# Criss-cross attention on eight cores: the values stored pixel by pixel, with all four channel chunks together

### Which function is being tuned?

```python
q = einsum('nchw,oc->nohw', x, wq) + bq[None, :, None, None]   # k and v likewise
e_row = einsum('ncyx,ncyi->niyx', q, k)
e_col = einsum('ncyx,ncix->niyx', q, k)          # its diagonal is set to -1e30
attn = softmax(concatenate([e_row, e_col], axis=1), axis=1)
a_row, a_col = attn[:, :w], attn[:, w:]
out = einsum('niyx,ncyi->ncyx', a_row, v) + einsum('niyx,ncix->ncyx', a_col, v)
return gamma * out + x
```

### What does the change do?

In memory the values lay by chunk, then pixel, then 512 B (the two halves of 128 channels); they now lie by pixel, with 2 KB for all four chunks. A store or load of 128 pixels is 128 packets of 2 KB instead of 512 of 512 B. A column tile is 4 columns of all four chunks, 96 packets of 8 KB, instead of 8 columns of one chunk, 96 packets of 4 KB; there are 24 of them, of 768 KB each, in five slots instead of eleven. The products go block by block, four chunks each, instead of by pairs of blocks. Before the last row block is finished two tiles can be asked for, where six could.

```diff
-CS = 11
+CS = 5
 STEPS = CH * NB
-WIDE = 2
-TILES = STEPS // WIDE
-PAIR = CH * WIDE
...
-        v_dram = nc.dram_tensor("v_dram", (CH, PX, 2 * P), F16, kind="Internal").ap()
+        v_dram = nc.dram_tensor("v_dram", (PX, CH * 2 * P), F16, kind="Internal").ap()
...
-        v_cols = v_dram.rearrange("g (y x) e -> g y x e", x=S)
+        v_cols = v_dram.rearrange("(y x) e -> y (x e)", x=S)
...
-        COL_T = WIDE * L * 2 * P * 2
-        slots = [addr(t) for t in (wv_hi, wv_lo)] + [RING + k * COL_T for k in (5, 0, 1, 2, 3, 4, 6, 7, 8)]
+        COL_T = L * CH * 2 * P * 2
+        slots = [addr(wv_hi)] + [RING + i * COL_T for i in range(CS - 1)]
-        col_tile = [at(f"col_tile{i}", [S, WIDE * L, 2, P], F16, a) for i, a in enumerate(slots)]
+        col_tile = [at(f"col_tile{i}", [S, L, CH, 2, P], F16, a) for i, a in enumerate(slots)]
...
# store_v (load_v takes the same two forms the other way round)
-                sp.dma_start(v_dram[:, b * BL + j * P:b * BL + (j + 1) * P, :].rearrange("g p e -> p g e"),
-                             v_tile[tile_slot(q)][:, :, :, :].rearrange("p g h c -> p g (h c)"))\
+                sp.dma_start(v_dram[b * BL + j * P:b * BL + (j + 1) * P, :],
+                             v_tile[tile_slot(q)][:, :, :, :].rearrange("p g h c -> p (g h c)"))\
...
             def load_col_tile(t):
-                j, g = divmod(t, CH)
                 if t >= CS:
-                    sp.wait_ge(s_cavg, WIDE * (t - CS + 1))
-                sp.dma_start(col_tile[t % CS][:, :, :, :].rearrange("p l h c -> p l (h c)"),
-                             v_cols[g, :, j * WIDE * L:(j + 1) * WIDE * L, :]).then_inc(s_cin[t % CS], 16)
+                    sp.wait_ge(s_cavg, CH * (t - CS + 1))
+                sp.dma_start(col_tile[t % CS][:, :, :, :, :].rearrange("p l g h c -> p (l g h c)"),
+                             v_cols[:, t * L * CH * 2 * P:(t + 1) * L * CH * 2 * P]).then_inc(s_cin[t % CS], 16)
...
-            for t in range(3):
-                load_col_tile(t)
+            load_col_tile(0)
             sp.wait_ge(s_rw, NB)
             load_col_exp(3)
-            sp.wait_ge(s_ravg, CH * (NB - 2))
-            load_col_tile(3)
             sp.wait_ge(s_ravg, CH * (NB - 1))
-            load_col_tile(4)
-            load_col_tile(5)
+            load_col_tile(1)
             sp.wait_ge(s_ravg, CH * NB)
-            for t in range(6, TILES):
+            for t in range(2, NB):
                 load_col_tile(t)
...
# ScalarE: the store of chunk g waits for
-                act.wait_ge(s_ckept, STEPS - PAIR + WIDE * (g + 1))
+                act.wait_ge(s_ckept, STEPS - CH + g + 1)
...
# TensorE and VectorE, the order of the steps
-                pair, g, part = t // PAIR, t % PAIR // WIDE, t % WIDE
-                j = WIDE * pair + part
+                j, g = divmod(t, CH)
...
-                if part == 0:
-                    wide = t // WIDE
-                    pe.wait_ge(s_cin[wide % CS], 16 * (wide // CS + 1))
+                    pe.wait_ge(s_cin[j % CS], 16 * (j // CS + 1))
...
-                if g < 2 and part == 0 and pair + 1 < NB // WIDE:
-                    turn_col_weights(WIDE * (pair + 1) + g)
+                if g == 0 and j + 2 < NB:
+                    turn_col_weights(j + 2)
```

More of the change, by code:

```diff
@@ L222, in criss_cross @@
         colw = [at(f"colw{i}", [S, 2, BL], F16, COLW_AT + i * BLOCK) for i in range(CW)]
-        COL_T = WIDE * L * 2 * P * 2
-        slots = [addr(t) for t in (wv_hi, wv_lo)] + [RING + k * COL_T for k in (5, 0, 1, 2, 3, 4, 6, 7, 8)]
-        assert len(slots) == CS and RING + 9 * COL_T <= exp_slots[3]
-        col_tile = [at(f"col_tile{i}", [S, WIDE * L, 2, P], F16, a) for i, a in enumerate(slots)]
+        COL_T = L * CH * 2 * P * 2
+        assert addr(wv_lo) == addr(wv_hi) + COL_T // 2
+        slots = [addr(wv_hi)] + [RING + i * COL_T for i in range(CS - 1)]
+        assert RING + (CS - 1) * COL_T <= exp_slots[3]
+        col_tile = [at(f"col_tile{i}", [S, L, CH, 2, P], F16, a) for i, a in enumerate(slots)]
         def by_line(ps):
@@ L416, in load_v @@
                     sp.wait_ge(s_ravg, CH * (b - 2))
-                sp.dma_start(v_tile[slot][:, :, :, :].rearrange("p g h c -> p g (h c)"),
-                             v_dram[:, b * BL + j * P:b * BL + (j + 1) * P, :].rearrange("g p e -> p g e"))\
+                sp.dma_start(v_tile[slot][:, :, :, :].rearrange("p g h c -> p (g h c)"),
+                             v_dram[b * BL + j * P:b * BL + (j + 1) * P, :])\
                     .then_inc(s_vin[slot], 16)
@@ L672, in col_weights_hi @@
                 if i >= CW:
-                    act.wait_ge(s_cavg, PAIR * ((i - CW) // WIDE + 1))
+                    act.wait_ge(s_cavg, CH * (i - CW + 1))
                 act.activation(colw[i % CW][:, 0, :], cw_ps[i % 2], ACT.Copy, scale=g_col[:, 0:1]).then_inc(s_cwhi, 1)
@@ L1043, in _ @@
                     .then_inc(s_ckept, 1)
-                if g < 2 and part and pair + 1 < NB // WIDE:
-                    col_weights_lo(WIDE * (pair + 1) + g)
+                if g == 0 and j + 2 < NB:
+                    col_weights_lo(j + 2)
         @block.tensor
@@ L1240, in _ @@
                     pe.wait_ge(s_cwlo, j + 1)
-                if part == 0:
-                    wide = t // WIDE
-                    pe.wait_ge(s_cin[wide % CS], 16 * (wide // CS + 1))
-                v = col_tile[t // WIDE % CS][:, part * L:(part + 1) * L, :, :]
+                    pe.wait_ge(s_cin[j % CS], 16 * (j // CS + 1))
                 for r in range(L):
                     for i, (half, a) in enumerate(((0, 0), (0, 1), (1, 0))):
-                        last = pe.matmul(c_ps[t % CB][:, r * S:(r + 1) * S], v[:, r, half, :],
+                        last = pe.matmul(c_ps[t % CB][:, r * S:(r + 1) * S], col_tile[j % CS][:, r, g, half, :],
                                          colw[j % CW][:, a, r * S:(r + 1) * S], start=i == 0, stop=i == 2)
                 last.then_inc(s_cavg, 1)
-                if g < 2 and part == 0 and pair + 1 < NB // WIDE:
-                    turn_col_weights(WIDE * (pair + 1) + g)
+                if g == 0 and j + 2 < NB:
+                    turn_col_weights(j + 2)
 def kernel(**inputs):
```

### What does the profiler show before the change?

How to read it: one execution, slowest core, us unless ns; L and a number is a source line. 1 busy time by engine, 2 the same in 40 slices (tenths; PEclk the granted TensorE clock), 3 DMA queues, 4 the chain that set the end, 5 groups by cost and what they waited for, 6 DMA issues and landing times.

```text
span 542.6 us, 10410 instructions; the slowest of 8 cores (537.1 to 542.6 us)
## 1 busy us (share of the span) xinstructions
PE 444.8 (82%) x3903; PEld 295.7 (54%) x3903; DVE 381.8 (70%) x690; ACT 261.9 (48%) x620; POOL 94.3 (17%) x138
## 2 busy tenths in 40 slices
PE   1689999999989999998899999999888699771000
PEld 0245454554544555553577777777888689771000
DVE  4888999999868888886577677766678687861000
ACT  2357777777765666663566666666631121100000
POOL 1011222222242222201111111111122212100000
PEclk9989999999999999998999999999898987876555
DMA  8438676776544787775598988889999999969998
GB/s 217 158 105 234 197 234 206 220 223 198 169 140 139 215 214 224 223 212 158 152 259 206 237 225 220 206 222 232 253 263 263 270 271 253 252 174 357 346 356 296
DMA packets 120962, 122.06 MB, mean 225 GB/s; under 512 B 6736, under 2 KB 112720, under 8 KB 120912
## 3 DMA queue, kind: packets, MB, share of 16 engines
q1 hardware_dynamic: 89664, 76.65, 52.1%
q10 hardware_dynamic: 31248, 44.75, 27.5%
HBM read 76.55 MB, written 44.83 MB: 224 GB/s over the span
## 4 chain that ended last, share of the span: by engine, by line
PE 60%; DVE 10%; DMA 9%; ACT 5%; issue 2%; SPq 2%; ACTq 1%; POOL 0%; DVEq 0%
PE bank L1081 27%; PE pair L1202 11%; PE pair L1066 10%; DMA col_tile<-v_dram 6%; PE pair L1247 5%; PE pair L1100 3%; ACT col_exp L720 2%; DVE xl_mid L804 2%; PE pair L1177 2%; DVE planes L1041 2%; DMA col_in<-col_exp_dram 2%; ACT xh_mid L611 1%; DVE stats L943 1%; DMA planes<-in_x 1%; PE bank L1247 1%
## 5 line engine op out<-in xcount | busy, mean ns | idle before, releaser
L1202 PE MATMUL pair<-roww,v_tile 128*128 128x192 f16 x864 | 77.2, 249 | 3.3 <-DMA v_tile<-v_dram 2.7
L1202 PEld LDWEIGHTS pair<-roww,v_tile 128*128 128x128 f16 x864 | 73.1, 99 | 8.9 <-DVE roww L1003 2.4
L817 DVE SCALAR_TENSOR_TENSOR v_tile<-bank,v_tile 128x512 f16<-128x512 f32 x72 | 49.2, 684 | 29.2 <-ACT v_tile L656 28.6
L1247 PE MATMUL pair<-colw,col_tile 96*128 96x96 f16 x960 | 57.6, 226 | 11.2 <-issue 6.3
L656 ACT ACTIVATE v_tile<-bank 128x512 f16<-128x512 f32 x72 | 42.5, 591 | 43.6 <-PE bank L1081 42.4
L1247 PEld LDWEIGHTS pair<-colw,col_tile 96*128 96x128 f16 x960 | 53.6, 110 | 12.8 <-DVE planes L1041 7.6
L1016 DVE SCALAR_TENSOR_TENSOR planes<-pair,u_row,planes 128x384 f32<-128x384 f32 x96 | 55.2, 613 | 6.3 <-PE pair L1202 3.7
L1041 DVE SCALAR_TENSOR_TENSOR planes<-pair,u_col,planes 128x384 f32<-128x384 f32 x80 | 46.8, 611 | 17.1 <-PE pair L1247 16.8
L629 ACT ACTIVATE planes<-planes,gbv 128x384 f32<-128x384 f32 x96 | 50.9, 604 | 0.0
L604 ACT ACTIVATE xh<-planes,sc_tab 128x1536 f16<-128x1536 f32 x24 | 37.8, 1576 | 25.6 <-DVE sc_tab L792 25.4
L797 DVE SCALAR_TENSOR_TENSOR xl<-planes,sc_tab,xh 128x768 f16<-128x768 f32 x48 | 46.6, 1010 | 0.7 <-ACT xh L604 0.7
(11 more groups left out here) (145 smaller groups left out, 828.1 us busy)
## 6 DMA issues: line engine op xcount, KB each, us to landing
v_dram<-v_tile SPq DMA_DIRECT2D x72, 256.0 KB, 3.7
col_tile<-v_dram SPq DMA_DIRECT2D x48, 384.0 KB, 15.6
out<-planes ACTq DMA_DIRECT2D x24, 768.0 KB, 17.3
planes<-in_x ACTq DMA_DIRECT2D x40, 384.0 KB, 4.1
v_tile<-v_dram SPq DMA_DIRECT2D x52, 256.0 KB, 5.7
planes<-in_x SPq DMA_DIRECT2D x32, 384.0 KB, 5.5
x_mid<-in_x ACTq DMA_DIRECT2D x28, 256.0 KB, 4.6
row_exp_dram<-row_st SPq DMA_DIRECT2D x24, 144.0 KB, 3.2
```

What stands on the lines that cost most here:

```text
L817: dve.scalar_tensor_tensor(out=v_tile[tile_slot(q)][:, :, 1, :], in0=v_ps[q % 2].rearrange("p (g c) -> p g c", g=CH), scalar=1.0 / P_SCALE ...
L1202: last = pe.matmul(into[:, j * S:(j + 2) * S], v[:, g, half, :], roww[b % 2][:, a, 2 * j:2 * j + 2, :].rearrange("p s n -> p (s n)"), star ...
L1247: last = pe.matmul(c_ps[t % CB][:, r * S:(r + 1) * S], v[:, r, half, :], colw[j % CW][:, a, r * S:(r + 1) * S], start=i == 0, stop=i == 2)
```

### What were the times without the change?

| | before |
|---|---|
| time, median of three runs | 543.88 us (543.55 to 545.31) |
| the profiled execution, its time | 544.43 us |
| its span on the slowest core | 542.6 us (cores: 537.1 to 542.6) |
| TensorE busy | 444.8 us (82%) |
| VectorE busy | 381.8 us (70%) |
| ScalarE busy | 261.9 us (48%) |
| DMA, all queues | 122.06 MB in 120,962 packets, mean 225 GB/s |
| 256 KB store of values, issue to landing | 3.7 us (72 of them) |
| 256 KB load of values for the rows | 5.7 us (52) |
| 384 KB load of a column tile | 15.6 us (48) |
| first product of the column stage, last product | 402.6 us, 490.3 us |

### What was predicted before the run?

TensorE was taken to bound the kernel up to about 400 us, then reading the values back. The terms 543.9 - 2 + 1.5 - 0.5 gave 543 us, 8 times in 10 between 535 and 550.

### What happened to the run time?

Change in run time: +1.4%.

The change made the kernel slower: 552.87 us (median of 4, 552.02 to 553.89) against 544.60 us, a ratio of 1.0141 with a 95% interval of 1.0116 to 1.0166.

A forecast was written before the change was run, and what follows sets the result against it.

The forecast's parts named there:

- The step that failed: Column stage: price goes by bytes (62.7 and 62.4 engine-us per MB), so 8 KB packets read at the same 263 GB/s.
- The rival I named: Column stage: 8 KB reads, 192 KB apart, lose 3%, adding 2 us; with other losses 549 us; slower had chance 0.35.
- Row stage: Row products: TensorE's waits for row values, 2.7 us, may shrink by about 2 us.
- Seam: Before the last row block: two tiles instead of six asked for, 3 us, about half hidden, so 1.5 us lost.
- End: Output stores: first chunk complete four steps before the products end instead of seven, its last load last; 0.5 us gained.

### Why was the prediction wrong?

I forecast 543.0 us, about no change, in a range of 535 to 550; it was 552.9, slower by 1.41% (1.0141, 1.0116 to 1.0166).

**Main cause.** One transfer of a column tile now brings 768 KB, 8 KB for each of 96 partitions, where it brought 384 KB, 4 KB for each, and the reads fell from 265.5 to 240.8 GB/s (means over eight cores, 420 to 465 us) in a stage that is bound by them. The tiles and the weights read beside them are 18.9 + 3.5 = 22.4 MB; that is 84.4 us at the old rate and 93.1 at the new (a part is read ahead of the first product), and the stretch from the first to the last column product went from 84.1 to 91.2 us. With each tile cut into two transfers of two columns, so 4 KB for each partition, and nothing else undone, the rate was 265.9 GB/s and the stretch 84.0 us: the 7.1 us came back. Whether the bytes for each partition or the size of the transfer counts is not shown: over 96 partitions the two change together.

**The step that failed: "The price goes by bytes, so I expect 8 KB packets to read at the same 263 GB/s".** I took two prices on SyncE's queue, 62.7 engine-us per MB (busy time summed over the 16 DMA engines) in the row stretch, 310 to 380 us, and 62.4 in the column stretch, 415 to 470 us, and read from their equality that the shape of a transfer does not count. The two stretches differed in more than the packets: 512 B packets and 2 KB for each partition in one, 4 KB for both in the other, and stores among the row transfers. The change pulled the prices apart, to 52.1 and 67.6. In the row stretch a megabyte got cheaper as the packets of values went from 512 B to 2 KB. In the column stretch the rate fell as one transfer put more into each of the 96 partitions: 288.5 GB/s for 2 KB, 265.5 to 265.9 for 4 KB, 240.8 to 244.5 for 8 KB. Packet length did next to nothing there: 8 KB for each partition in packets of 2 KB, by padding each pixel, read at 244.5.

**The rival I named had the right end and the wrong size, and the distance in it was no cause.** I gave the slower side as reads of 8 KB, 192 KB apart, that lose 3%. They lost 9%. The distance has no part that shows: with the rows 196 KB apart the rate was 241.6 GB/s. The Trainium skill, page DMA: Bandwidth & Descriptors, section Latency and other measured facts, tells of rates that halve as the row pitch grows to 4 MiB and come back with 4 KiB of padding; here, at 192 KB, the padding brought back nothing.

**Row stage, forecast 2 us gained by shorter waits for row values.** Nothing was gained: the wait for row values grew from 3.8 to 4.6 us (mean of the cores), and the first column product came 1.2 us later. That loss is not clear of the spread, as the variants of the changed kernel had their first column product at 402.8 to 404.8 us, and the kernel before with its column tiles asked for late had it at 404.2, against 402.9 before. The DMA share there did fall, from 84.3% to 74.3% on the queue of SyncE (mean of the cores, 310 to 380 us), but between 360 and 380 us TensorE was busy for all of 20.00 us both times, so the room was worth nothing. The wait sits at the end, where the last block's values share the engines with column weights and the first column tile. On five of the eight cores the clock fell behind that wait: the last 36 row products took 299 to 364 ns each on the mean, where they took 246 ns on every core before, and the 36 together 4.2 us instead of 3.3 (mean of the cores); on the slowest the granted clock of that stretch was 0.50. The forecast had no term for this.

**Seam, forecast 1.5 us lost because fewer bytes of column tiles can be asked for before the row stage ends.** The transfers do run low between 405 and 410 us, at 217 GB/s instead of 260 (mean of the cores; 137 on the slowest). But the late request alone, put into the kernel before, gave 1.0015 (0.9964 to 1.0065) and a mean span 0.2 us shorter: too small to be told from zero. And with the seam as changed and each tile in two transfers, the column stage took no longer than before.

**End, forecast 0.5 us gained at the output stores.** The first output store came 2.4 us ahead of the end of the products before and 1.1 us after, so 1.3 us were lost. The first store waits for all but three of the 96 steps, where it waited for all but six (the forecast had four and seven), so fewer products are left to run beside the stores; the forecast booked a gain for this without a row. In the bytes moved (GB/s in 40 slices of 0.25 us, before from 480 us, then after from 488 us) the gap between the last load and the first store is longer:

```profile
GB/s 279 229 246 197 147 197 180 180 98 131 82 49 49 16 33 16 66 0 0 0 0 0 0 0 0 0 0 0 295 393 418 393 418 418 442 393 443 418 418 442
```

```profile
GB/s 229 197 328 164 262 164 295 197 262 131 229 131 197 98 164 164 33 0 33 0 0 0 66 0 0 0 0 0 0 0 0 0 0 0 0 442 516 393 418 467
```

On these two cores (the slowest of each execution) 11 slices are empty before, 2.75 us; after, 18 slices, 4.5 us, hold next to nothing. The kernel with two transfers for each tile is still 2.3 us of mean span above the one before: its column stage also starts 1.2 us later, and its first store also comes only 1.0 us ahead of the last product.

**What the layout is worth.** The layout in memory did not cost the 7.1 us. With the same layout and each tile in four transfers of one column the kernel took 0.9933 of before (0.9895 to 0.9972). That gain need not be the layout's: no run cut the tiles of the kernel before in the same way, and at equal bytes for each partition (4 KB) the changed kernel's mean span was 542.3 us against 540.0.

### What carries over to other kernels?

Where a stage is bound by DMA, don't read a new transfer's price off another stretch, even when two stretches agree: take transfers of the same shape on the on-chip side, with the same number of partitions and the same bytes for each. A load that fills long runs of each partition is worth cutting along the run, into several transfers that each go over all partitions, before a new layout is judged by it; a cut across the partitions made things worse here. And spare DMA capacity in a stage in which TensorE is full buys nothing.

### What did the runs show of the hardware that I had not expected?

For loads into 96 partitions with all 16 engines busy, the rate fell as one transfer put more bytes into a partition in a row: 288.5, 266 and 241 GB/s for 2, 4 and 8 KB. At 8 KB the packet length and the places in memory changed little: 240.8 GB/s in packets of 8 KB, 244.5 in packets of 2 KB, 243.4 from four places 48 KB apart. A cut across the partitions cost: 224 GB/s for 8 KB into 48 partitions. In the row stretch of the kernel with padded rows, where each transfer of values went in two parts over fewer partitions, a megabyte cost 59.8 engine-us instead of 53.9. The Trainium skill, page SBUF — State Buffer, section The DMA setup-cost knee (why "@ 1 MiB" ≠ asymptote), advises the largest single transfer one can form; here, with several transfers always in flight, 768 KB in one transfer read at 241 GB/s and 192 KB over the same 96 partitions at 288, so the measurement decides against it for this stage.

Why the larger transfers are slow stays open, and also whether it is the long run in one partition or the size of the transfer. The two change together over 96 partitions. The run with 48 partitions kept the run and halved the size, but its cut across the partitions may be what slows it, and how much of its 224 GB/s is due to that is not known.
